# Half of an output product issued one round later, inside the gathers; row comparisons ahead of the token mixer; layer norm centred by TensorE

## The chip, the cores and the metric

The kernel runs on one NeuronCore of a Trainium2 chip. The metric is the time of one execution on the device in microseconds, as the median of several runs. Of TensorE, VectorE (DVE), ScalarE (ACT), GpSimd (POOL) and SyncE (SP), SP issues most DMA transfers; all five run their own instruction lists and meet only at semaphores.

## What is computed

One decoder layer over 8 sequences of 128 tokens with 256 channels, each of three parts followed by a residual sum and a layer norm (mean, variance, no weights). The reference, cut to what matters:

```python
# 1: gated scan over 4 x 512 tokens
gates, values = split(einsum('btc,dc->btd', x, W) + b)
hidden = associative_scan(g2*g1, g2*v1 + v2; sigmoid(gates), tanh(values))
x = layernorm(x + hidden)
# 2: WKV recurrence of x as key with ctx_2048 as value, carried (aa, bb, pp) along each sequence
x = layernorm(x + wkv(8, 128, 256, time_decay, time_first, x, ctx_2048))
# 3: product-key experts
h = silu(x @ W_up.T + b_up) @ W_down.T + b_down             # 256 -> 1024 -> 128
q = (h @ W_q.T).reshape(..., 2, 8 heads, 64)
scores, idx = top_k(einsum(q, keys), 8)                     # two halves, 45 keys each
sc, indices = top 8 of the 64 sums, per head                # expert = ix * 45 + iy
z = silu(einsum('btd,bthkd->bthk', h, down_embed[indices]) * softmax(sc))
x = layernorm(x + einsum('bthk,bthkd->btd', z, up_embed[indices]))
```

## The kernel before

The 8 sequences are taken in four groups of two (`GT` = 256 token columns), channels on partitions. A group passes through a *mixer* part and an *expert* part. Every engine has a list written out by hand, and the order in it is fixed by `one_round(experts, mixers, ahead)`: a round does the expert part of one group, the first half of the experts' search for the next (`mixers`), and the gated scan and WKV of the one after that (`ahead`). There are three rounds (the third without an `ahead`), a prologue and a tail for the last group. All is unrolled; the lists are ordinary Python loops.

TensorE's round is, in its order: `gather` 0 to 3 (L1139, one-hot rows against the table Z, 192 small bf16 matmuls each, filling one PSUM bank each), with `mean` and `var` (L1046, L1056) of the mixers' second layer norm between them; `up` 0 to 3 and `down` (the hidden layer); `sim` for two sequences; `attn` of the group ahead; eight `spread`s (L1155, weighted one-hots multiplied out) alternating with eight `turn`s (L1173, transposes); `z_step` 0 to 9 (L1122, the table Z of the next group in three bf16 parts, through a ring of four banks that ScalarE empties); between them `outp` 0 to 7 (L1183), the output product in eight parts of four f32 products, four parts for each sequence, in banks 0 and 1; and `slots`.

VectorE multiplies each gathered bank with the column one-hots (`gather`, L866), sums, weighs and builds `wcols` 0 to 3 (L894), which `spread`s 0/1, 2/3, 4/5, 6/7 read; finds the best eight of each head (`best`, L772); runs the scan, `choose1` to `choose4`, which end in the slots `bp` (L844); `wkv1` to `wkv3`, which end in the WKV output `y` (L770); the four comparisons `row` (L861) and `col`; and the last layer norm, `out_stats` and `out_norm` (L905, L910), which reads banks 0 and 1. Layer norm before: TensorE makes the mean with `mean_w` (1/256 everywhere) in half a bank, VectorE subtracts it (L695), ScalarE squares (L467), TensorE means the squares into the other half of the bank, ScalarE takes the root, VectorE the reciprocal (L702) and the product (L704).

SP sends `a16` to DRAM when `bp` is there and reads it back broadcast to all partitions as `oh_row`, four quarters (L321), transposes quarters 0 and 1 when their comparison is done and quarters 2 and 3 after the last gather (L332), and stores the output (L337). ScalarE also loads function tables when the function changes (square root, Silu, exponent). On the way, `wkv3` runs partly on GpSimd.

## Time and profile before

| what | value |
|---|---|
| median of 3 runs | 446.52 us (445.43 to 447.85) |
| the profiled execution | 447.92 us |
| its span, first to last instruction | 446.1 us |
| TensorE busy (matmuls) | 356.4 us, 80% |
| VectorE busy | 291.3 us, 65% |
| ScalarE busy | 174.7 us, 39% |
| TensorE's mean granted clock | 0.795 of full speed |
| instruction fetches, queue q8 | 44 packets, 0.72 MB |

The span is that of one execution under the profiler; all durations below come from it. A granted clock of 1.00 is 2.4 GHz and 0.50 is 1.2 GHz. "issue" as a releaser means that the profile shows nothing that the engine waited for. Matmuls have the line of the helper that records them (L1028), so they are told apart by their tiles. A row such as `201.38 3.39 PE ... x165` is a run of 165 equal instructions that starts at 201.38 us and lasts 3.39; an f32 product of 256 columns shows as two matmuls.

### The profile page before, as it was taken

How to read it: one execution, taken by the hardware profiler on the slowest of the kernel's cores; microseconds unless marked ns; L12 is line 12 of the kernel's file. 1: busy time of each engine (PE TensorE's matmuls, PEld its weight loads, DVE VectorE, ACT ScalarE, POOL GpSimd, SP SyncE). 2: the span in 40 equal slices, each digit the busy share in tenths (PEclk: the TensorE clock that was granted, in tenths of full speed). 3: DMA queues.
4: the chain of work that ended last, by engine and by line, in shares of the span. 5: the costliest groups of instructions: out<-in, count | busy, mean ns of one | idle time of the engine just before them, and what ended most of it. 6: DMA issues, size and time to landing. Idle time of an engine off the chain costs nothing.

```text
span 446.1 us, 12810 instructions
## 1 busy us (share of the span) xinstructions
PE 356.4 (80%) x5592; PEld 305.7 (69%) x5592; DVE 291.3 (65%) x949; ACT 174.7 (39%) x327; POOL 37.7 (8%) x38
## 2 busy tenths in 40 slices
PE   5440794294899988996899979998999699978885
PEld 4230482263788767995797767987986589878785
DVE  2279546997574489899580799899726972746101
ACT  2351154292012286771203466940134566401520
POOL 7005104001000000060000000130000000000000
PEclk9675589596556998997559989995579899955999
DMA  8900100008918200099219000594090007914600
GB/s 261 343 1 0 47 1 1 1 0 330 243 25 130 62 3 1 17 388 196 46 28 164 2 3 2 199 287 109 4 190 2 3 3 291 254 51 89 107 1 24
DMA packets 75783, 43.61 MB, mean 98 GB/s; under 512 B 68944, under 2 KB 72528, under 8 KB 73424
## 3 DMA queue, kind: packets, MB, share of 16 engines
q1 hardware_dynamic: 74672, 41.21, 37.1%
q0 software_dynamic: 480, 1.57, 1.6%
q8 instruction: 44, 0.72, 0.7%
q10 hardware_dynamic: 576, 0.01, 0.1%
q14 instruction: 11, 0.09, 0.1%
HBM read 24.83 MB, written 1.18 MB: 58 GB/s over the span
## 4 chain that ended last, share of the span: by engine, by line
PE 69%; DVE 15%; issue 6%; DMA 4%; ACT 4%; SPq 1%; DVEq 0%; ACTq 0%
PE bank L1028 50%; PE bank L1199 13%; DVE sidx L784 3%; PE bank L1118 2%; PE bank L1180 2%; DMA oh_row<-oh_row 2%; DVE sval L779 2%; SPq L332 1%; DMA oh_row<-a_scratch 1%; DVE bb L760 1%; DMA wa<-attn_WT 1%; PE bank L1195 1%; DVE wcol L899 1%; DVE rstd L702 1%; DVE y L716 1%
## 5 line engine op out<-in xcount | busy, mean ns | idle before, releaser
L1028 PE MATMUL bank<-Z,oh_row 128*64 128x16 bf16 x3072 | 81.9, 204 | 20.7 <-issue 13.9
L1028 PEld LDWEIGHTS bank<-Z,oh_row 128*64 128x64 bf16 x3072 | 79.6, 149 | 26.8 <-issue 26.6
L1199 PE MATMUL bank<-ue,A 128*128 128x256 f32 x256 | 61.5, 388 | 0.0
L1199 PEld LDWEIGHTS bank<-ue,A 128*128 128x128 f32 x256 | 59.0, 307 | 2.5
L533 ACT CAST Z<-bank 128x512 bf16<-128x512 f32 x96 | 50.3, 598 | 21.8 <-PE bank L1028 16.7
L1028 PE MATMUL bank<-hT,deT 128*128 128x256 f32 x128 | 36.4, 411 | 13.6 <-DVE sidx L784 13.6
L1028 PEld LDWEIGHTS bank<-hT,deT 128*128 128x128 f32 x128 | 31.5, 306 | 16.2 <-issue 15.5
L1028 PE MATMUL bank<-aa,wup 128*128 128x256 f32 x128 | 38.1, 468 | 0.5 <-DVE aa L704 0.5
L1028 PEld LDWEIGHTS bank<-aa,wup 128*128 128x128 f32 x128 | 30.5, 242 | 7.1 <-issue 1.2
L899 DVE TENSOR_TENSOR wcol<-oh_col,w 64x1536 bf16<-64x1536 bf16 x32 | 30.4, 951 | 7.3 <-PE bank L1028 6.9
L864 DVE TENSOR_SCALAR oh_row<-oh_row,row_id 128x4096 bf16<-128x4096 bf16 x16 | 23.9, 1516 | 16.5 <-DMA oh_row<-a_scratch 16.4
L1028 PE MATMUL bank<-y,mean_w 128*128 128x256 f32 x32 | 14.6, 605 | 22.7 <-DVE y L770 14.8
L563 ACT COPY AT<-bank 128x512 f32<-128x512 f32 x32 | 18.6, 588 | 21.3 <-PE bank L1028 21.3
L1028 PEld LDWEIGHTS bank<-y,mean_w 128*128 128x128 f32 x32 | 8.4, 290 | 25.9 <-issue 19.3
L1028 PE MATMUL bank<-xT,wa 128*128 128x256 f32 x64 | 19.2, 467 | 8.6 <-DMA wa<-attn_WT 5.5
L406 POOL TENSOR_TENSOR scr<-scr,vT 128x512 f32<-128x512 f32 x4 | 7.5, 1876 | 205.4 <-ACT scr L489 205.4
L1180 PE MATMUL bank<-ident,AT 128*128 128x128 f32 x128 | 22.8, 306 | 1.4 <-ACT A L567 0.8
L1028 PEld LDWEIGHTS bank<-xT,wa 128*128 128x128 f32 x64 | 15.2, 242 | 12.5 <-DMA wa<-attn_WT 5.5
L1028 PE MATMUL bank<-oh_row,wcol 128*32 128x128 bf16 x768 | 18.8, 258 | 6.0 <-issue 5.5
L784 DVE FIND_INDEX8 sidx<-sval,bank 128x8 uint32<-128x45 f32 x128 | 23.1, 204 | 0.0
L1028 PEld LDWEIGHTS bank<-oh_row,wcol 128*32 128x32 bf16 x768 | 16.2, 155 | 9.8 <-issue 8.0
L554 ACT ACTIVATE wr<-zs 128x64 f32<-128x64 f32 x8 | 2.0, 255 | 53.1 <-DVE zs L884 53.1
(152 smaller groups left out, 530.4 us busy)
## 6 DMA issues: line engine op xcount, KB each, us to landing
oh_row<-a_scratch SPq DMA_DIRECT2D x16, 1024.0 KB, 7.7
ue<-up_embed SPq DMA_DIRECT2D x1, 2048.0 KB, 11.8
wup<-W_upT SPq DMA_DIRECT2D x1, 1024.0 KB, 7.5
deT<-down_embed_T SPq DMA_DIRECT2D x1, 1024.0 KB, 7.2
out<-AT SPq DMA_DIRECT2D x4, 256.0 KB, 3.4
xT<-xT_in POOLq DMA_DIRECT2D x3, 256.0 KB, 7.8
vT<-ctxT_in POOLq DMA_DIRECT2D x3, 256.0 KB, 8.1
wa<-attn_WT SPq DMA_DIRECT2D x1, 512.0 KB, 4.2
```

Source lines behind the costliest of these rows:

```text
L332: sp.dma_start_transpose(oh_rowT[n], oh_row[:, n * QP:(n + 1) * QP, :].rearrange("p t s -> p (t s)")).then_inc(s_ohrT[n], 16)
L406: nc.gpsimd.tensor_tensor(num, ea[:, W:2 * W], vT[:, :, :].rearrange("p k t -> p (k t)"), ALU.mult)
L533: nc.scalar.copy(Z3[:, part, 2 * n:2 * n + 2, :].rearrange("p b t -> p (b t)"), ps_ring[n % 4][:, :]).then_inc(s_zpart[part], 1)
L563: nc.scalar.copy(AT[:, n % 2, :], ps_pair[n % 2][:, :]).then_inc(s_at, 1)
L779: last = nc.vector.max(sval[:, r, hf, h, :], ps[:, h * NK:(h + 1) * NK])
L784: last = nc.vector.max_index(sidx[:, r, hf, h, :], sval[:, r, hf, h, :], ps[:, h * NK:(h + 1) * NK])
L864: nc.vector.tensor_scalar(o, o, row_id[:, 0:1], None, ALU.is_equal).then_inc(s_ohr, 1)
L899: last = nc.vector.tensor_tensor(wcol[rows, n % 2, :, r * NB:(r + 1) * NB, :], oh_col[rows, :, c].unsqueeze(1).broadcast_to([SLOTS, 3, NB, ...
L1028: return nc.tensor.matmul(out_, lhsT, rhs, start=start, stop=stop)
L1118: nc.tensor.matmul(ps_ring[n % 4][:, :], neg_ident[:, :], Z3[:, part, 2 * n:2 * n + 2, :].rearrange("p b t -> p (b t)"), start=False, stop ...
L1180: last = nc.tensor.transpose(ps_turn[:, q * P:(q + 1) * P], AT[:, n % 2, q * P:(q + 1) * P], ident[:, :])
L1199: last = nc.tensor.matmul(ps_out[r][:, 0:D], A[:, r, b, :], ue[:, b, :], start=False, stop=b == NB - 1, skip_group_check=True)
```

## The change

Three things are done together.

- Of the eight output parts of a group, 0 to 3 stay between the z steps of their own round and 4 to 7 are issued in the next round (for the last but one group in the tail) between the gathers; the statistics, the norm and the store of that group move there too, and the gathers get other banks (3, 4, 2, 7), so that banks 0 and 1 stay with the output.
- VectorE does `best` 0 and 1 back to back, `wcols` 2 and 3 after them, and all four `row` comparisons before `wkv2` and `wkv3`. In the prologue `wkv2(1)` goes behind `choose4` and `wkv3(1)` behind the rows. Mean and variance of the group ahead go from between the spreads into the z steps, and `mean(mixers, 1)` behind gather 2. ScalarE's list follows.
- Layer norm is centred by TensorE: two weight matrices (1 − 1/256 on the diagonal and −1/256 elsewhere; −1/256 everywhere) give y − mean for both halves of the channels in a whole bank, from which ScalarE squares and VectorE multiplies; VectorE's subtraction and its semaphore `s_cen` are gone. The variance goes to another bank.

The diff, cut to its core:

```diff
-        ps_gather = (bank[6], bank[7], bank[2], bank[1])
+        ps_gather = (bank[3], bank[4], bank[2], bank[7])
         ps_ln = bank[5]
         ps_turn = bank[0]
+        ps_var = (bank[2][:, 0:GT], bank[6][:, 0:GT])
...
+                if not first_group(experts):
+                    store(experts - 1)
                 rows(mixers)
                 turn_rows(mixers, 0)
                 turn_rows(mixers, 1)
-                store(experts)
...
+            store(GROUPS - 2)
...
+            nc.gpsimd.memset(centre_off[:, :], -1.0 / D)
+            nc.gpsimd.memset(centre_own[:, :], -1.0 / D).then_inc(s_centre, 1)
+            pool.wait_ge(s_centre, 1)
+            nc.gpsimd.affine_select(out=centre_own[:, :], in_=centre_own[:, :], compare_op=ALU.not_equal,
+                                    fill=1.0 - 1.0 / D, base=0, pattern=[[-1, P]], channel_multiplier=1)
...
-                act.wait_ge(s_cen, g * 2 + n + 1)
+                act.wait_ge(s_mean, g * 2 + n + 1)
                 nc.scalar.activation(warm[:, 0:1], eps[:, 0:1], ACT.Sqrt)
-                nc.scalar.activation(sq[:, :, :], (x1, x2)[n][:, :, :], ACT.Square).then_inc(s_sq, 1)
+                nc.scalar.activation(sq[:, :, :], ps_ln[:, :].rearrange("p (k t) -> p k t", k=KC),
+                                     ACT.Square).then_inc(s_sq, 1)
 
             def var(g, n):
 
                 act.wait_ge(s_var, g * 2 + n + 1)
-                nc.scalar.activation(rstd[:, :], ps_ln[:, GT:2 * GT], ACT.Sqrt, bias=eps[:, 0:1]).then_inc(s_rstd, 1)
-                if n == 1 and not first_group(g):
-
-                    nc.scalar.activation(warm[:, 0:1], eps[:, 0:1], ACT.Silu)
+                nc.scalar.activation(rstd[:, :], ps_var[n], ACT.Sqrt, bias=eps[:, 0:1]).then_inc(s_rstd, 1)
+
+            def silu_table():
+                nc.scalar.activation(warm[:, 0:1], eps[:, 0:1], ACT.Silu)
...
                 mean(mixers, 1)
                 var(mixers, 1)
+                if not first_group(experts):
+                    out_stats(experts - 1)
+                silu_table()
                 weigh(experts, 0)
+                up(mixers, 0)
                 weigh(experts, 1)
-                for n in range(4):
+                for n in range(1, 4):
                     up(mixers, n)
                 down(mixers)
                 if ahead is not None:
                     attn(ahead)
                 spread(experts, 0)
-                for n in range(1, 6):
+                for n in range(1, 5):
                     spread(experts, n)
                     turned(experts, n - 1)
                 indices(mixers)
-                spread(experts, 6)
-                turned(experts, 5)
+                for n in range(5, NBANK):
+                    spread(experts, n)
+                    turned(experts, n - 1)
+                turned(experts, NBANK - 1)
+                z_step(mixers, 0)
+                z_step(mixers, 1)
                 if ahead is not None:
                     mean(ahead, 0)
-                spread(experts, 7)
-                turned(experts, 6)
+                z_step(mixers, 2)
                 if ahead is not None:
                     var(ahead, 0)
-                turned(experts, 7)
-                for i in range(4):
-                    z_step(mixers, i)
+                z_step(mixers, 3)
                 choose2(mixers)
+                z_step(mixers, 4)
                 keep(mixers)
-                z_step(mixers, 4)
+                z_step(mixers, 5)
+                z_step(mixers, 6)
                 if ahead is not None:
                     uk_sum(ahead)
-                z_step(mixers, 5)
+                for i in range(7, 10):
+                    z_step(mixers, i)
                 if ahead is not None:
                     wkv1(ahead)
-                for i in range(6, 8):
-                    z_step(mixers, i)
                 slots(mixers)
...
+            out_stats(GROUPS - 2)
+            silu_table()
...
-            def mean(g, n):
-                dve.wait_ge(s_mean, g * 2 + n + 1)
-                nc.vector.tensor_tensor((x1, x2)[n][:, :, :], y[:, :, :],
-                                        ps_ln[:, 0:GT].unsqueeze(1).broadcast_to([P, KC, GT]),
-                                        ALU.subtract).then_inc(s_cen, 1)
 
             def var(g, n):
                 d = (x1, x2)[n]
                 dve.wait_ge(s_rstd, g * 2 + n + 1)
                 (first_step, mix_step)[n](g, nc.vector.reciprocal(rstd[:, :], rstd[:, :]))
-                dve.wait_ge(s_cen, g * 2 + n + 1)
-                nc.vector.tensor_tensor(d[:, :, :], d[:, :, :], rstd[:, :].unsqueeze(1).broadcast_to([P, KC, GT]),
+                nc.vector.tensor_tensor(d[:, :, :], ps_ln[:, :].rearrange("p (k t) -> p k t", k=KC),
+                                        rstd[:, :].unsqueeze(1).broadcast_to([P, KC, GT]),
                                         ALU.mult).then_inc(s_ln, 1)
...
+                else:
+                    dve.wait_ge(s_mean, g * 2)
...
                 gather(experts, 0)
-                mean(mixers, 1)
                 gather_sum(experts, 0)
                 gather(experts, 1)
                 gather_sum(experts, 1)
                 weigh1(experts, 0)
                 var(mixers, 1)
-                weigh2(experts, 0)
                 gather(experts, 2)
                 gather_sum(experts, 2)
-                wcols(experts, 0)
-                wcols(experts, 1)
+                if not first_group(experts):
+                    out_stats(experts - 1, 0)
+                    out_stats(experts - 1, 1)
+                weigh2(experts, 0)
                 gather(experts, 3)
                 gather_sum(experts, 3)
                 weigh1(experts, 1)
+                if not first_group(experts):
+                    out_norms(experts - 1)
+                wcols(experts, 0)
                 weigh2(experts, 1)
+                wcols(experts, 1)
                 best(mixers, 0)
+                best(mixers, 1)
                 wcols(experts, 2)
-                best(mixers, 1)
+                wcols(experts, 3)
                 if ahead is not None:
                     scan(ahead)
-                wcols(experts, 3)
-                if ahead is not None:
-                    mean(ahead, 0)
                 choose1(mixers)
                 choose2(mixers)
-                if ahead is not None:
-                    var(ahead, 0)
                 choose3(mixers)
                 choose4(mixers)
                 if ahead is not None:
+                    var(ahead, 0)
                     wkv1(ahead)
+                for n in range(NQ):
+                    row(mixers, n)
+                if ahead is not None:
                     wkv2(ahead)
-                row(mixers, 0)
-                row(mixers, 1)
-                if ahead is not None:
                     wkv3(ahead)
-                row(mixers, 2)
-                row(mixers, 3)
                 col(mixers)
-                out_stats(experts, 0)
-                out_stats(experts, 1)
-                out_norm(experts, 0)
-                out_norm(experts, 1)
...
             wkv2(0)
             wkv3(0)
-            mean(0, 1)
-            dve.wait_ge(s_cen, 2)
             scan(1)
             var(0, 1)
-            mean(1, 0)
             var(1, 0)
             wkv1(1)
-            wkv2(1)
             best(0, 0)
             best(0, 1)
             choose1(0)
             choose2(0)
             choose3(0)
             choose4(0)
-            wkv3(1)
+            wkv2(1)
             for n in range(NQ):
                 row(0, n)
+            wkv3(1)
             col(0)
...
             weigh1(GROUPS - 1, 0)
+            out_stats(GROUPS - 2, 0)
+            out_stats(GROUPS - 2, 1)
+            out_norms(GROUPS - 2)
+            out_restart()
             weigh2(GROUPS - 1, 0)
+            gather(GROUPS - 1, 2)
+            gather_sum(GROUPS - 1, 2)
             wcols(GROUPS - 1, 0)
             wcols(GROUPS - 1, 1)
-            for n in range(2, NQ):
-                gather(GROUPS - 1, n)
-                gather_sum(GROUPS - 1, n)
+            gather(GROUPS - 1, 3)
+            gather_sum(GROUPS - 1, 3)
             weigh1(GROUPS - 1, 1)
...
-                for k in range(KC):
-                    last = mm(ps_ln[:, 0:GT], mean_w[:, :], y[:, k, :], k == 0, k == KC - 1)
+                for c in range(KC):
+                    for k in range(KC):
+                        last = mm(ps_ln[:, c * GT:(c + 1) * GT], (centre_own if k == c else centre_off)[:, :], y[:, k, :],
+                                  k == 0, k == KC - 1)
                 last.then_inc(s_mean, 1)
...
-                if j >= 2 and not first_group(g):
-
-                    pe.wait_ge(s_gused, (g - 1) * NQ + j - 1)
+                if j != 2 and not first_group(g):
+
+                    pe.wait_ge(s_gused, (g - 1) * NQ + (1, 2, 0, 4)[j])
...
+            def outp_of_last(g, n):
+
+                if not first_group(g):
+                    outp(g - 1, n)
+
             def one_round(experts, mixers, ahead):
 
 
                 gather(experts, 0)
+                outp_of_last(experts, 4)
+                gather(experts, 1)
+                outp_of_last(experts, 5)
+                gather(experts, 2)
                 mean(mixers, 1)
-                gather(experts, 1)
+                outp_of_last(experts, 6)
+                outp_of_last(experts, 7)
                 var(mixers, 1)
-                gather(experts, 2)
                 gather(experts, 3)
                 for j in range(4):
...
-                for n in range(1, 6):
+                for n in range(1, NBANK):
                     spread(experts, n)
                     turn(experts, n - 1)
+                z_step(mixers, 0)
+                turn(experts, NBANK - 1)
+                z_step(mixers, 1)
                 if ahead is not None:
                     mean(ahead, 0)
-                spread(experts, 6)
-                turn(experts, 5)
-                spread(experts, 7)
-                turn(experts, 6)
+                z_step(mixers, 2)
+                z_step(mixers, 3)
                 if ahead is not None:
                     var(ahead, 0)
-                z_step(mixers, 0)
-                turn(experts, 7)
-                z_step(mixers, 1)
-                for i in range(2, 7):
-                    z_step(mixers, i)
-                    outp(experts, i - 2)
+                outp(experts, 0)
+                z_step(mixers, 4)
+                z_step(mixers, 5)
+                outp(experts, 1)
+                z_step(mixers, 6)
+                z_step(mixers, 7)
+                outp(experts, 2)
+                z_step(mixers, 8)
+                z_step(mixers, 9)
+                outp(experts, 3)
                 slots(mixers)
-                for i in range(7, 10):
-                    z_step(mixers, i)
-                    outp(experts, i - 2)
...
             mean(0, 1)
             var(0, 1)
-            pe.wait_ge(s_rstd, 2)
+            up(0, 0)
             mean(1, 0)
-            up(0, 0)
             var(1, 0)
             for n in range(1, 4):
                 up(0, n)
             score_weights()
-            pe.wait_ge(s_rstd, 3)
+            pe.wait_ge(s_ln, 3)
             down(0)
...
             for n in range(NQ):
                 gather(GROUPS - 1, n)
+                outp(GROUPS - 2, n + 4)
```

## Rows read from the trace of the kernel before

**Rows 1.** The page: its head, and the instruction queue (packets, MB, share of 16 engines).
```profile
span 446.1 us, 12810 instructions
...
q8 instruction: 44, 0.72, 0.7%
```

**Rows 2.** TensorE's timeline, stage starts; columns: start us, us, engine, line, operation, count, [idle before].
```profile
107.65 4.49 PE L1028 MATMUL bank<-Z,oh_row 128*64 128x16 bf16 x162 [6.35 <-DVE oh_row L864]
...
149.41 2.69 PE L1028 MATMUL bank<-score_w,hT 128*128 128x360 f32 x8 [0.56 <-ACT hT L509]
...
201.38 3.39 PE L1028 MATMUL bank<-Z,oh_row 128*64 128x16 bf16 x165
...
245.08 2.69 PE L1028 MATMUL bank<-score_w,hT 128*128 128x360 f32 x8 [0.56 <-ACT hT L509]
...
297.05 3.46 PE L1028 MATMUL bank<-Z,oh_row 128*64 128x16 bf16 x168
...
336.86 2.69 PE L1028 MATMUL bank<-score_w,hT 128*128 128x360 f32 x8 [0.56 <-ACT hT L509]
...
383.57 4.01 PE L1028 MATMUL bank<-Z,oh_row 128*64 128x16 bf16 x197
```

**Rows 3.** TensorE's timeline, gathers of rounds 0 and 1 and of the tail.
```profile
125.81 10.05 PE L1028 MATMUL bank<-Z,oh_row 128*64 128x16 bf16 x359 [0.60 <-issue]
...
209.12 0.87 PE L1028 MATMUL bank<-Z,oh_row 128*64 128x16 bf16 x27 [4.34 <-issue]
...
388.64 3.11 PE L1028 MATMUL bank<-Z,oh_row 128*64 128x16 bf16 x128 [1.05 <-issue]
393.74 3.59 PE L1028 MATMUL bank<-Z,oh_row 128*64 128x16 bf16 x128 [1.99 <-issue]
```

**Rows 4.** Stretches of round 1: length, PE, PEld, DVE, ACT, POOL busy, clock, DMA.
```profile
209.10:231.50 22.40, 20.55 (x611) 18.73 (x610) 14.84 (x29) 3.16 (x7) 0.00 (x0) 0.50 0.31 59
231.50:236.20 4.70, 4.70 (x17) 3.77 (x14) 3.43 (x8) 1.08 (x3) 0.00 (x0) 0.50 0.82 152
236.20:251.10 14.90, 14.34 (x62) 11.42 (x61) 4.36 (x46) 3.84 (x10) 0.00 (x0) 1.00 0.57 94
```

**Rows 5.** TensorE's timeline: cold `up`, cold gathers 2 and 3, one warm output part.
```profile
53.54 3.75 PE L1028 MATMUL bank<-aa,wup 128*128 128x256 f32 x8 [0.53 <-DVE aa L704]
...
221.21 10.41 PE L1028 MATMUL bank<-Z,oh_row 128*64 128x16 bf16 x384
...
278.24 1.94 PE L1199 MATMUL bank<-ue,A 128*128 128x256 f32 x8
```

**Rows 6.** TensorE's timeline: mean and first z of round 1, spread 6 of round 2.
```profile
261.86 1.13 PE L1028 MATMUL bank<-y,mean_w 128*128 128x256 f32 x4 [1.82 <-DVE y L718]
...
269.97 1.04 PE L1028 MATMUL bank<-hT,deT 128*128 128x256 f32 x4
...
352.12 1.42 PE L1028 MATMUL bank<-oh_row,wcol 128*32 128x128 bf16 x48 [3.69 <-issue]
```

**Rows 7.** VectorE's timeline, rounds 1 and 2 (same columns).
```profile
221.83 1.75 DVE L702 RECIPROCAL rstd<-rstd 128x256 f32<-128x256 f32 x1 [0.51 <-ACT rstd L472]
...
253.02 1.92 DVE L899 TENSOR_TENSOR wcol<-oh_col,w 64x1536 bf16<-64x1536 bf16 x2 [1.44 <-PE bank L1028]
...
281.23 0.29 DVE L842 TENSOR_REDUCE esum<-esc 128x16 f32<-128x128 f32 x1 [1.66 <-ACT esc L544]
...
375.00 1.29 DVE L864 TENSOR_SCALAR oh_row<-oh_row,row_id 128x4096 bf16<-128x4096 bf16 x1 [6.35 <-DMA oh_row<-a_scratch]
```

**Rows 8.** TensorE's timeline, tail: last gathers, spread 0, first output matmuls.
```profile
397.74 9.20 PE L1028 MATMUL bank<-Z,oh_row 128*64 128x16 bf16 x315 [0.42 <-issue]
...
408.05 2.79 PE L1028 MATMUL bank<-oh_rowT,wcol 128*32 128x128 bf16 x96 [1.10 <-DVE AT L872]
...
425.73 1.16 PE L1195 MATMUL bank<-ident,x2keep 128*128 128x128 f32 x8 [0.67 <-ACT A L567]
```

**Rows 9.** VectorE's timeline, prologue: the second scan of `wkv2(1)`.
```profile
74.23 2.22 DVE L760 TENSOR_TENSOR_SCAN bb<-scr 128x512 f32<-128x512 f32 x1
```

44 lines of the change are left out of this document (22 added, 22 removed).

## The prediction

> **What bounds the kernel now.** I read the stage starts on TensorE first, then its idle gaps, then the granted clock by stretch, then VectorE's list. The span is 446.1 us [rows 1]. TensorE's stage starts [rows 2] cut it into a prologue (107.65), three rounds and a tail. In a round two legs alternate. The *gather leg* runs from gather 0 to `sim`: 41.8, 43.7 and 39.8 us. The *spread and z leg* runs from `sim` to the next gather 0: 52.0, 52.0 and 46.7. The tail, from gather 0 to the end, is 62.5. So the work is to price both legs, the prologue and the tail.
>
> The gather leg is bound by TensorE's instruction supply and clock. In round 1 gather 0 stops 165 matmuls in and waits 4.34 us for "issue"; in the tail two such gaps lie exactly 128 matmuls apart [rows 3]. The instruction queue moved 0.72 MB in 44 packets [rows 1], 16 KB each, and 128 matmuls with their loads are 256 instructions, so I read a gap as a late page of instructions. At gather speed, 3.39/165 = 20.5 ns a matmul [rows 2], a page lasts 2.6 us. The page that ended the gap at 209.12 could be asked for when the one before it began, and so took 2.6 + 4.34 = 7.0 us; the tail's took 2.6 + 1.05 = 3.7 and 3.1 + 1.99 = 5.1. In that gap the clock fell; it stayed at 0.50 from 209.1 to 236.2 through three gathers, mean and variance, and was 1.00 only after 4.7 us of `up` matmuls [rows 4]. A gather costs 3.9 us warm and 10.41/2 = 5.2 cold, an f32 matmul 0.22 warm (1.78 for eight) and 0.44 cold (3.54 for eight) [rows 5].
>
> The other leg is bound by VectorE's chain from `best` through `choose4` to the row broadcast, and by TensorE's product work: TensorE waits 1.82 us for the next group's scan before its mean [rows 6], and then for `wcols` 3, which VectorE has behind `best` 1.
>
> **The change, part by part.**
>
> *Spread and z leg, rounds 0 and 1.* Before, the first z matmul came at 269.97 [rows 6], 24.9 us after `sim`. After: `best` 0 and 1 take VectorE from +1.6 to +11.3, `wcols` 2 and 3 (1.92 each [rows 7]) to +15.2. Spread 4 waits for `wcols` 2 until +13.3, about 1.5 us; ScalarE's four index copies now stand between turn 3 and spread 5 and hold the turns by about 2. No mean, variance or scan wait is left there, so z starts near +20.9: 4.0 us gained. The z stretch was 297.05 − 269.97 = 27.1. It loses four output parts (−7.1) and takes in the mean, now eight matmuls (+1.8), and the variance (+0.9): 22.7. ScalarE carries 24 casts, two table loads, squares and exponents in it, with the second table load before the exponent that `choose4` waits for (it waited 1.66 already [rows 7]); laid end to end it costs TensorE about 1 more: 23.8. Sum +44.7 against 52.0, −7.3. The rows keep up: `bp` at +34.0, the broadcast 6.4 later [rows 7], row 0 compared by +43.4 behind `wkv1`. `wkv2`, `wkv3` and `col` now stand behind all four rows, so `y` is ready only 15.6 us into the gather leg, before its mean in any of the cases below but the fastest.
>
> *Same leg, round 2.* No attention covers `best`: spread 4 waits about 5 us for `wcols` 2 where spread 6 waited 3.69 for `wcols` 3 (put down to "issue" [rows 6]). z starts at +20.9, and without the mean, variance and scan gather 0 follows at +42.3, held by ScalarE's casts and not by TensorE: 46.7 becomes 42.3, −4.4, though 7.1 of product left.
>
> *Gather leg, round 0.* Nothing is held back yet. Before, mean and variance ran inside the page waits: when the page came at 125.81, 359 matmuls of gathers were left and both were done [rows 3]. After, gathers 0 to 2 run alone, reach the same matmul with the same page, and mean (3.8 cold), the wait for the squares (1.0) and the variance (2.1) follow bare: +6.9, less 0.5 of a gap: +6.4.
>
> *Gather leg, rounds 1 and 2.* Four output parts come in: 7.1 warm, 14.2 cold. Counting matmuls (192 a gather, 8 an output part), the page boundary in gather 0 falls about 177 in, so gather 0 still stops, 3.6 us after it starts; the transposes, issued as row 0 is compared, start 1.3 us before it. With a page of 5 to 7 us the stop lasts 2 to 3.4 us, and the clock falls as it did. If it stays down until the mean, variance ends at +34.4. Then a chain decides, not TensorE: `rstd` 0.5, reciprocal 1.75 [rows 7] and product 0.7, gather 2 and sum 1.7, two output statistics 1.2, root 0.35, Silu table 1.5, weigh 0.25, `weigh2` 0.9, gather 3 and sum 1.75, `weigh1` and weigh 0.55, three Silus 2.55, last `down` 1.1, `hT` 0.5: an estimate of 15.3, so `sim` at +49.7. If the first cold output part brings the clock back, variance ends at 27.5 and `sim` is at +42.8. The mean's or the variance's four cold matmuls between gathers (1.8 us each) did not bring it back, 4.7 us of `up` did [rows 4]; a cold output part, 3.54, lies between. I take the middle, 46.3 and 46.0: +2.6 and +6.2.
>
> *Tail.* Four output parts of the last-but-one group are laid between the gathers, whose last ended 23.4 us in [rows 8]: with them 27 if the clock is soon back, 35 cold, I take 31. What I hold to be the largest term is a wait: VectorE has `out_stats(GROUPS-2, 1)` ahead of `weigh2(0)`, gathers 2 and 3 and all `wcols`, and it waits for output part 7, which TensorE issues last, after gather 3. Spread 0 waits for VectorE's gather 3. So after part 7: statistics, root and norm 2.35, Silu table and weigh (partly beside them) to 2.85, `weigh2` to 3.8, gather 2 to 5.55, two `wcols` to 9.4, gather 3 to 10.5. TensorE stands 10.5 us where it stood 1.10 [rows 8]. Spreads and turns then take 16.7 (17.7 before, from 408.05 to 425.73; the transposes no longer hold them), and the end from 425.73 is 20.4 as before. 31 + 27.2 + 20.4 = 78.6 against 62.5: +16.1. Queued behind this wait are also the store on SP and ScalarE's first spread copy.
>
> *Prologue and centring.* Each mean is eight matmuls for four (+1.8 cold) and saves VectorE's subtraction and its hop (0.9): +1 us twice in the chain. Mean (1,0) no longer hides in the wait ahead of `up(0,0)`, since it overwrites the whole bank: with its squares' wait about +2.6. `sim` moves by some 5.3 us. But `best` did not start at `sim`: `wkv2(1)` held VectorE to 76.45 [rows 9], and it now stands behind `choose4`. First scores at 76.8: +0.4 in all, −1 to +2 by the clock. The two fills and the select on GpSimd, a microsecond at the start, lie under the weight load.
>
> **Sum.** +0.4 + 6.4 − 7.3 + 2.6 − 7.3 + 6.2 − 4.4 + 16.1 = +12.7 on the span, 458.8. The profiled execution took 447.92, 1.8 more than its span and 1.4 above the median 446.52; on the median the forecast is 459.2.
>
> **Rivals.**
> - *Pages come in time (faster).* The place is the page boundary in gather 0; it decides if an output part between gathers (16 instructions in 1.8 us) lets the next page land before it is needed, from page times under about 3 us. Then the clock holds: variance ends at +22, `sim` at +37.4 in rounds 1 and 2 (−8.9 and −8.6 against the forecast), the tail's gathers take 24.5 (−6.5): 435.2. Against it: every page in the gathers took 3.7 us or more, and the boundary lies before the first output part. The Trainium skill's page "Runtime: NRT & Kernel Launch" (Instruction fetch mechanics) says the next 16 KiB block is fetched while the current one runs and that this is hidden by the pace of issue. By that rule the gaps would be something else, and the change would be on this rival's side; the 128-matmul spacing [rows 3] speaks against the word hidden.
> - *Clock back at the first output part.* Rounds 1 and 2 give 3.5 us each back, the tail 4: 448.2. No row shows 3.5 us of dense cold work among gathers.
> - *Cold until the mean everywhere*: +3.4, +3.5 and +4: 470.
> - *The comparison doesn't come earlier*: ScalarE's exponent or the broadcast holds `bp` where it was, and the −7.3 fall away: about 474.
>
> **How the numbers follow.** Forecast (452 to 466) 0.53, pages in time 0.17, clock back early 0.14, cold 0.12, no earlier comparison 0.04. Faster by over 0.5% (about what a measurement of this kernel tells from no change, below 444.3): the second case and a little of the third, 0.18. Within 0.5%: 0.10. Slower: 0.72. The range reaches down through the early-clock case to 441 and up past the cold one to 472; most of the faster case and the last are left out.
>
> **What would show it.** Right: VectorE idle before `out_stats` in the tail with TensorE idle about 10 us before spread 0; an "issue" gap inside gather 0 of rounds 1 and 2 and the clock at 0.50 after it; `sim` to gather 0 near 45 us. Wrong: a gather leg near 37 us at clock 1.00, or spread 0 right behind output part 7.

## The result

The changed kernel is slower, by less than forecast. Its nine executions have a median of 455.53 us (449.05 to 460.10) against 446.14 (443.66 to 447.85) for the kernel before; the ratio is 1.011, 95% interval 1.006 to 1.016. Two more comparisons of the unaltered changed kernel, further down, gave 1.025 (1.014 to 1.036) and 1.022 (1.016 to 1.027), with medians of 457.72 and 454.39. The forecast was 459.2 (441 to 472). The nine executions of the changed kernel spread over 11 us, those of before over 4; the ratio leaves out the four of the nine that lie over 1.5% above the fastest, so it is smaller than that of the two medians (1.021).

Three executions of the changed kernel were profiled. Their stages, from the stage starts on TensorE as in [rows 2], in us:

| stage | before | forecast | first profile | second | third |
|---|---|---|---|---|---|
| prologue | 107.65 | +0.4 | 106.08 | 110.08 | 109.12 |
| gather leg, round 0 | 41.8 | +6.4 | 42.61 | 44.52 | 42.37 |
| spread and z leg, round 0 | 52.0 | −7.3 | 43.81 | 43.85 | 43.80 |
| gather leg, round 1 | 43.7 | +2.6 | 47.70 | 45.96 | 47.13 |
| spread and z leg, round 1 | 52.0 | −7.3 | 43.81 | 43.83 | 43.85 |
| gather leg, round 2 | 39.8 | +6.2 | 45.36 | 48.33 | 45.33 |
| spread and z leg, round 2 | 46.7 | −4.4 | 42.16 | 42.16 | 42.17 |
| tail | 62.5 | +16.1 | 75.37 | 75.67 | 75.73 |
| span | 446.1 | +12.7 | 446.9 | 454.4 | 449.5 |

The spread-and-z legs repeat to 0.05 us. What differs between executions is the prologue and the gather legs. (The first and third profiles are among the shortest executions of their sets, so the spans are below the medians.)

The page of the first profile, its head and the instruction queue (packets, MB, share), answering [rows 1]:

```profile
span 446.9 us, 12857 instructions
...
q8 instruction: 44, 0.72, 0.7%
```

As many packets of instructions are fetched as before; the mean granted clock is 0.849 where it was 0.795. TensorE's timeline, round 0's gather leg (columns: start us, us, engine, line, operation, count, [idle before, releaser]); these answer [rows 2], [rows 3] and [rows 5]:

```profile
106.08 4.18 PE L1040 MATMUL bank<-Z,oh_row 128*64 128x16 bf16 x150 [5.03 <-DVE oh_row L876]
111.90 3.59 PE L1040 MATMUL bank<-Z,oh_row 128*64 128x16 bf16 x128 [1.64 <-issue]
117.82 3.59 PE L1040 MATMUL bank<-Z,oh_row 128*64 128x16 bf16 x128 [2.33 <-issue]
123.47 4.75 PE L1040 MATMUL bank<-Z,oh_row 128*64 128x16 bf16 x170 [2.06 <-issue]
128.15 1.22 PE L1040 MATMUL bank<-y,centre_own 128*128 128x256 f32 x2
129.16 1.91 PE L1040 MATMUL bank<-y,centre_off 128*128 128x256 f32 x4
130.87 0.86 PE L1040 MATMUL bank<-y,centre_own 128*128 128x256 f32 x2
132.50 1.13 PE L1040 MATMUL bank<-sq,mean_w 128*128 128x256 f32 x4 [0.78 <-ACT sq L478]
133.56 3.99 PE L1040 MATMUL bank<-Z,oh_row 128*64 128x16 bf16 x192
137.48 7.19 PE L1040 MATMUL bank<-aa,wup 128*128 128x256 f32 x32
```

Gathers 0 to 2 stop every 128 matmuls; mean and variance then come bare, as forecast. But the last pair of the mean's matmuls takes 0.86 and not 1.22, the variance 1.13 and not 2.1, and `up` 7.19 where it took 9.60: the clock is back before gather 3. The line of `up` in round 0 before:

```profile
135.79 9.60 PE L1028 MATMUL bank<-aa,wup 128*128 128x256 f32 x32
```

The same in round 1, and in the tail up to spread 0, which answers [rows 8]:

```profile
192.50 3.63 PE L1040 MATMUL bank<-Z,oh_row 128*64 128x16 bf16 x178
199.56 0.55 PE L1040 MATMUL bank<-Z,oh_row 128*64 128x16 bf16 x14 [3.43 <-issue]
...
398.22 3.38 PE L1213 MATMUL bank<-ue,A 128*128 128x256 f32 x8
411.87 2.79 PE L1040 MATMUL bank<-oh_rowT,wcol 128*32 128x128 bf16 x96 [10.28 <-DVE AT L884]
```

The stop in gather 0 comes after 178 matmuls and lasts 3.43 us (forecast 177 and 2 to 3.4). TensorE stands 10.28 us ahead of spread 0 (forecast 10.5). VectorE's timeline shows why, in the same columns:

```profile
401.63 0.43 DVE L919 BATCH_NORM_STATS2 stats<-bank 128x6 f32<-128x256 f32 x1 [14.60 <-PE bank L1213]
402.84 0.99 DVE L929 TENSOR_SCALAR AT<-bank,mv,vo 128x256 f32<-128x256 f32 x2
405.28 1.01 DVE L884 TENSOR_TENSOR zsel<-bank,oh_col 128x512 f32<-128x512 f32 x1
406.92 3.86 DVE L911 TENSOR_TENSOR wcol<-oh_col,w 64x1536 bf16<-64x1536 bf16 x4
410.81 1.01 DVE L884 TENSOR_TENSOR AT<-bank,oh_col 128x512 f32<-128x512 f32 x1
```

It waits 14.60 us for output part 7, and statistics, norm, `weigh2`, gather 2, two `wcols` and gather 3 all follow one after another.

### The profile page after: what moved, and what is told of

Read it like the earlier page. It is cut to its first block, busy times and chain, and to the rows that moved or that the text cites. A ratio compares the mean times of both kernels' runs of the same rounds, so it can differ in the third digit from the quotient of the medians.

```text
span 446.9 us, 12857 instructions
## 1 busy us (share of the span) xinstructions
PE 349.6 (78%) x5624; PEld 296.9 (66%) x5624; DVE 283.6 (63%) x941; ACT 172.4 (39%) x328; POOL 35.7 (8%) x41
## 4 chain that ended last, share of the span: by engine, by line
PE 67%; DVE 13%; ACT 9%; issue 8%; DMA 2%; DVEq 0%; SPq 0%
PE bank L1040 46%; PE bank L1213 14%; PE bank L1194 3%; ACT Z L545 2%; PE bank L1132 2%; DVE sidx L796 1%; ACT scr L534 1%; DVE rstd L712 1%; DMA oh_row<-a_scratch 1%; DMA wa<-attn_WT 1%; PE bank L1209 1%; DVE wcol L911 1%; DVE sval L791 1%; DVE scr L779 1%; ACT AT L575 1%
## 5 line engine op out<-in xcount | busy, mean ns | idle before, releaser
L1040 PE MATMUL bank<-Z,oh_row 128*64 128x16 bf16 x3072 | 70.0, 208 | 20.4 <-issue 15.4
L1040 PEld LDWEIGHTS bank<-Z,oh_row 128*64 128x64 bf16 x3072 | 67.6, 130 | 25.3 <-issue 25.3
L1213 PE MATMUL bank<-ue,A 128*128 128x256 f32 x256 | 70.9, 431 | 0.9 <-issue 0.9
L1213 PEld LDWEIGHTS bank<-ue,A 128*128 128x128 f32 x256 | 62.9, 311 | 5.4 <-issue 1.2
L712 DVE RECIPROCAL rstd<-rstd 128x256 f32<-128x256 f32 x8 | 14.0, 1751 | 43.7 <-ACT rstd L484 43.7
L1040 PE MATMUL bank<-aa,wup 128*128 128x256 f32 x128 | 32.5, 412 | 3.5 <-DVE aa L713 3.2
L1040 PEld LDWEIGHTS bank<-aa,wup 128*128 128x128 f32 x128 | 25.9, 206 | 8.9 <-issue 4.1
L1040 PE MATMUL bank<-y,centre_own 128*128 128x256 f32 x32 | 13.7, 520 | 18.5 <-DVE y L782 14.8
L1040 PE MATMUL bank<-oh_rowT,wcol 128*32 128x128 bf16 x768 | 16.4, 243 | 10.3 <-DVE AT L884 10.3
L1040 PEld LDWEIGHTS bank<-oh_rowT,wcol 128*32 128x32 bf16 x768 | 14.6, 155 | 13.1 <-DVE AT L884 10.6
```

The lines of the kernel that those rows point to most:

```text
L712: (first_step, mix_step)[n](g, nc.vector.reciprocal(rstd[:, :], rstd[:, :]))
L1040: return nc.tensor.matmul(out_, lhsT, rhs, start=start, stop=stop)
L1213: last = nc.tensor.matmul(ps_out[r][:, 0:D], A[:, r, b, :], ue[:, b, :], start=False, stop=b == NB - 1, skip_group_check=True)
```

## The experiments

All are edits of the changed kernel. The stages of each profiled execution, read like those above ("z" is the spread and z leg), with its span and the ratio to the kernel before:

| kernel | prologue | gather 0 | z 0 | gather 1 | z 1 | gather 2 | z 2 | tail | span | ratio (95%) |
|---|---|---|---|---|---|---|---|---|---|---|
| tail order | 108.96 | 42.42 | 43.86 | 47.64 | 43.86 | 45.30 | 42.16 | 67.20 | 441.4 | 0.997 (0.992–1.002) |
| last kept | 109.09 | 42.53 | 43.83 | 45.02 | 43.80 | 45.00 | 48.73 | 64.80 | 442.8 | 1.007 (1.002–1.012) |
| mean only | 105.93 | 47.26 | 43.55 | 46.27 | 43.55 | 45.79 | 42.17 | 75.68 | 450.2 | 1.008 (1.003–1.013) |
| mean only, again | 105.33 | 47.49 | 43.52 | 43.52 | 43.57 | 41.62 | 42.19 | 79.26 | 446.5 | 1.012 (1.008–1.016) |
| late transposes | 104.23 | 38.73 | 46.08 | 48.77 | 49.17 | 43.31 | 45.99 | 78.62 | 454.9 | 1.012 (1.002–1.021) |
| none held | 106.06 | 42.86 | 50.37 | 38.99 | 50.36 | 38.32 | 48.75 | 66.19 | 441.9 | 1.000 (0.995–1.006) |
| none held, transposes at the gather | 108.08 | 44.27 | 50.37 | 44.37 | 50.35 | 43.23 | 48.69 | 65.14 | 454.5 | 1.024 (1.016–1.031) |
| three parts ahead | 107.80 | 47.80 | 43.82 | 45.49 | 43.84 | 47.62 | 42.19 | 70.94 | 449.5 | 0.994 (0.989–0.999) |
| three parts, bank, `wcols` | 110.05 | 44.42 | 43.79 | 45.33 | 43.84 | 45.10 | 41.02 | 68.95 | 442.5 | 0.989 (0.984–0.994) |
| the same, transposes after gather 0 | 106.20 | 42.79 | 43.82 | 48.40 | 43.84 | 48.51 | 40.47 | 68.17 | 442.2 | 1.000 (0.996–1.004) |

### The changed kernel again

> The changed kernel once more, unaltered, beside the others, with another profiled execution. Theory (its executions differ in whether the granted clock comes back at the held output parts of rounds 1 and 2 and of the tail): the legs of round 0, and all spread-and-z legs, agree within 0.5 us with the first profile, and a longer execution has its extra time in the gather legs of rounds 1 and 2, in the tail's gathers and in the prologue's loads. Rival (something else, the same everywhere): all stages are longer by the same share. Median of its runs 450 to 458.

The second profile (454.4 against 446.9 of the first) has its extra time where the theory put it, and at one place more: prologue +4.0, gather legs +1.9, −1.7 and +3.0, tail +0.3, z legs within 0.04. Round 0's leg was to agree within 0.5 and does not: `up` took 8.87 us there for 7.19, the clock having fallen once more. Its third execution under the profiler stands with the centring, below.

### The tail's order

```diff
-            out_stats(GROUPS - 2, 0)
-            out_stats(GROUPS - 2, 1)
-            out_norms(GROUPS - 2)
-            out_restart()
             weigh2(GROUPS - 1, 0)
...
             weigh2(GROUPS - 1, 1)
+            out_stats(GROUPS - 2, 0)
+            out_stats(GROUPS - 2, 1)
+            out_norms(GROUPS - 2)
+            out_restart()
             wcols(GROUPS - 1, 2)
...
-        ob = AT[:, 0, :].rearrange("p (r d) -> p r d", r=PAR)
+        ob = sb("ob", [P, PAR, D], F32)
```

(ScalarE's root goes behind its two `weigh`, and its first spread copy no longer waits for the store.)

> Of the changed kernel only the tail is reordered: VectorE takes the last-but-one group's output statistics and norm after the last `weigh2` and ahead of `wcols` 2, ScalarE takes its root after the two `weigh`, and the normed output has a buffer of its own, so that the first spread copy needn't wait for its store. Theory (a queue on VectorE): the 10.28 us that TensorE waits before spread 0 were gathers 2 and 3, `weigh2` and two `wcols` standing behind statistics that waited for output part 7; they now run beside the held parts, the wait falls under 1.5 us, the tail goes from 75.4 to 66 to 68 us and the whole is 8 to 9.5 us shorter than the changed kernel. Rival (the next wait takes its place): the norm now stands ahead of `wcols` 2, and spread 1 and spread 4 wait for it and the clock falls again in the tail: 4 us or less come back.

The tail fell from 75.37 to 67.20, and the ratio to 0.997: the whole loss of the change. TensorE's timeline at that place:

```profile
400.61 3.47 PE L1210 MATMUL bank<-ue,A 128*128 128x256 f32 x8
404.01 1.01 PE L1037 MATMUL bank<-oh_rowT,wcol 128*32 128x128 bf16 x48
406.83 1.43 PE L1037 MATMUL bank<-oh_rowT,wcol 128*32 128x128 bf16 x48 [1.82 <-DVE ob L926]
```

Spread 0 follows output part 7 without a wait. Of the rival a little is true: spread 1 now waits 1.82 us for the norm. The queue on VectorE is shown: 8.2 us of the tail go with its order, and with the buffer and ScalarE's order that it needs.

### The last group's parts kept in their round

```diff
+                if experts == GROUPS - 2:
+                    for n in range(6):
+                        outp(experts, n)
+                        z_step(mixers, 4 + n)
+                    outp(experts, 6)
+                    outp(experts, 7)
...
             for n in range(NQ):
                 gather(GROUPS - 1, n)
-                outp(GROUPS - 2, n + 4)
```

> Of the changed kernel only the last-but-one group is treated otherwise: its output parts 4 to 7 are not held back into the tail but run in its own round among the z steps, and its store is issued ahead of the last two transposes. Rounds 0 and 1 still hold theirs back. Theory (the tail is where holding back is dear, since there no layer norm, `up` or attention lies between the gathers): the tail goes from 75.4 back to 62 to 64 us, the last round's spread-and-z leg from 42.2 to 45 to 49 (four warm parts, 1.78 each, partly under ScalarE's casts): 6 to 10 us shorter than the changed kernel in all. Rival (the product costs the same wherever it lies): the leg takes the whole 7.1 and more for ScalarE's waits, and the tail's gathers come no faster, with the clock down: 3 us or less.

The tail fell by 10.6 to 64.80, and the leg of round 2 grew by 6.57 to 48.73. Net 4.0, between the theory's 6 and the rival's 3: in the z leg the parts cost 6.57 of their 7.1. That is more than they cost in a tail whose order is right: there tail and leg together are 67.20 + 42.16 = 109.4, here 113.5.

### The centring undone

```diff
-                for c in range(KC):
-                    for k in range(KC):
-                        last = mm(ps_ln[:, c * GT:(c + 1) * GT], (centre_own if k == c else centre_off)[:, :], y[:, k, :],
-                                  k == 0, k == KC - 1)
+                for k in range(KC):
+                    last = mm(ps_ln[:, 0:GT], mean_w[:, :], y[:, k, :], k == 0, k == KC - 1)
```

(and VectorE's subtraction back, ScalarE's squares from its result)

> Of the changed kernel only the centring is undone: TensorE forms the mean again with two matmul passes (four, instead of the sixteen that write a whole bank), VectorE subtracts it, ScalarE squares VectorE's result; places in the order stay. Theory (the dense matmuls pay by the clock): in round 0 the bare mean brought the granted clock back at 131.4 us, ahead of gather 3 and `up`; without it `up` runs cold again, 9.6 instead of 7.2 us, and gather 3 5.2 instead of 4.0; round 0's gather leg goes from 42.6 to 45 to 47, the other two stay within 1.5, the prologue within 1.5: 2 to 5 us longer than the changed kernel. Rival (centring is only a price): every mean in the chain gets some 1 us shorter and none gets a slower clock: 3 to 7 us shorter.

> The changed kernel, unaltered, beside the one with the centring undone, on one chip. If the centring is worth its clock: its median is 2 to 5 us below the other's, and round 0's gather leg is 42 to 45 us. If the centring is only a price: its median is 3 to 7 above the other's, and round 0's gather leg is now short, now long.

> The changed kernel with only the centring undone, a second time, for more executions. Theory (dense matmuls pay by the clock): round 0's gather leg is 46 to 48 us again, with `up` at 9.5 to 10.1, and the median 2 to 5 above the changed kernel's. Rival (a price of about 1 us for each mean in the chain, prologue, rounds 1 and 2, and the leg of round 0 was chance): the median is 3 to 7 below it.

(The new mean is eight matmuls, not the sixteen of the first of these texts.)

Round 0's gather leg was 47.26 and 47.49 us, with `up` at 10.05 and 10.00, as the theory had it. Stretches of TensorE in the second of these, round 0: gathers 0 to 2, mean and variance, gather 3, `up` (columns: stretch; length; busy us and count of PE, PEld, DVE, ACT, POOL; granted clock; DMA share; GB/s):

```profile
105.40:128.00 22.60, 16.14 (x577) 15.73 (x577) 14.79 (x17) 0.00 (x0) 0.74 (x1) 0.50 0.83 201
128.00:133.60 5.60, 4.06 (x11) 2.33 (x10) 0.69 (x1) 0.72 (x2) 0.00 (x0) 0.50 0.01 3
133.60:138.80 5.20, 5.20 (x193) 5.18 (x192) 4.46 (x7) 2.12 (x4) 0.00 (x0) 0.50 0.02 3
138.80:148.60 9.80, 9.80 (x36) 8.14 (x33) 6.86 (x13) 2.66 (x7) 0.00 (x0) 0.71 1.04 165
```

and in the changed kernel's first profile, gathers 0 to 2, mean, variance and gather 3, `up`:

```profile
106.10:128.10 22.00, 15.97 (x576) 15.69 (x576) 14.76 (x17) 0.00 (x0) 0.74 (x1) 0.50 0.84 210
128.10:131.70 3.60, 3.60 (x13) 2.54 (x9) 0.00 (x0) 0.00 (x0) 0.00 (x0) 0.54 0.00 0
132.50:137.50 5.00, 5.00 (x197) 4.56 (x197) 3.28 (x3) 2.13 (x4) 0.00 (x0) 1.00 0.01 3
137.50:144.50 7.00, 7.00 (x36) 6.15 (x33) 6.58 (x16) 2.66 (x7) 0.00 (x0) 1.00 1.02 149
```

In both the gathers ran at 0.50 (1.2 GHz). After four matmuls of a mean, a wait and four of a variance the clock was still 0.50; after eight dense ones it was 1.00 (2.4 GHz). It doesn't always come: in the kernel with three parts ahead (451.80 us in that execution, its median is 444.93) the same mean was followed by a cold variance (2.08), and that leg took 47.80.

In the sum the theory falls all the same. On one chip the centring undone had a median of 452.14 and 1.012 (1.008 to 1.016) against 454.39 and 1.022 (1.016 to 1.027) for the changed kernel; the first pair, 1.008 and 1.011, shows nothing. By these two pairs the centring costs 1 to 4 us in all, with 5 us of gain in round 0 in it. Where the price lies is less clear: the two prologues (105.93, 105.33) are short, but prologues with the centring ran from 104.23 to 110.08; rounds 1 and 2 of the second profile are 3.6 and 3.7 short, those of the first are not.

### The transposes of quarters 0 and 1 after the gathers

```diff
-                if n < 2:
+                if n < 2 and g == GROUPS - 1:
                     sp.wait_ge(s_ohr, g * NQ + n + 1)
                 else:
                     sp.wait_ge(s_g, g * NQ + NQ + BASE)
```

> Of the changed kernel only the DMA transposes of the first two quarters of one-hot rows are moved, in rounds 0 to 2: they are issued when the round's four gathers have ended and not as the rows are compared (the tail's stay). Theory (the late page): the 3.4 us stop in gather 0 is a page of instructions that the transposes' traffic delays; without them the stop falls to 1.4 us or less as the tail's smaller ones, the clock holds or comes back sooner, rounds 1 and 2 save 4 to 9 us each in the gather leg, the whole 8 to 18; spread 0 waits at most 2 us for the transposes, which take some 13.7 us for two. Rival (the stop has nothing to do with the transposes): it stays at 3 us or more, the clock falls at the same place, and the whole is within 2 us, or longer by what spread 0 then waits.

The stops shrink, though not to the 1.4 us of the theory, and the sum fails. Rounds 0 and 1, TensorE's timeline:

```profile
104.23 4.18 PE L1040 MATMUL bank<-Z,oh_row 128*64 128x16 bf16 x150 [5.36 <-DVE oh_row L876]
110.54 11.93 PE L1040 MATMUL bank<-Z,oh_row 128*64 128x16 bf16 x426 [2.13 <-issue]
...
189.04 3.63 PE L1040 MATMUL bank<-Z,oh_row 128*64 128x16 bf16 x178
194.45 0.55 PE L1040 MATMUL bank<-Z,oh_row 128*64 128x16 bf16 x14 [1.78 <-issue]
```

In round 0 the second and third stop (2.33 and 2.06) are gone and the leg is 38.73, 3.9 less; in round 1 the stop fell from 3.43 to 1.78. The 426 matmuls of round 0 that follow the one stop are dense for 11.93 us, and the granted clock is 0.50 over all of it. The clock still fell in round 1 (its leg 48.77), and with the transposes now beside the spreads the z legs are 2.3 to 5.4 longer (in round 0 spread 3 stops 2.01 us for "issue"). The ratio is no better than the change's.

### No part held back, and the transposes at the gather

```diff
                 gather(experts, 0)
-                outp_of_last(experts, 4)
                 gather(experts, 1)
-                outp_of_last(experts, 5)
...
+                for n in range(6):
+                    outp(experts, n)
+                    z_step(mixers, 4 + n)
...
```

> Of the changed kernel the holding back is undone in all rounds: output parts 4 to 7 run in their own round among the z steps, none lies between gathers; the centring and the order on VectorE stay. Theory (the gathers run at the pace at which instructions arrive, not of TensorE, so that output parts between them cost little): gathers 0 to 2 of round 1 take 22 us without parts as they took 22 with two of them, the gather legs of rounds 1 and 2 fall only from 47.7 and 45.4 to 42.5 to 45, while the spread-and-z legs grow by 6 to 7 each in rounds 0 to 2 and the tail falls by 10 to 11: 1 to 5 us longer than the changed kernel, 5 to 8 longer than the one that undoes it for the last group alone. Rival (a part costs the same wherever it lies, or more with the clock down): the gather legs fall by 7 to 10 each, and the whole is 8 to 13 shorter than the changed kernel.

The rival holds: the gather legs fell by 8.7 and 7.0, not by 0.4 to 5, and the median by 10.0 us against the changed kernel on the same chip (447.69 and 457.72). The three z legs grew by 6.6 each and the tail fell by 9.2. Ratio 1.000. So holding back saves 19.7 us in the z legs and costs 15.7 in the gather legs and 9.2 in the tail, and the other two parts of the change come to nothing together. But are 15.7 the parts' own price? In this kernel the transposes start 5.7 us ahead of gather 0 (193.58 on SP, 199.29 on TensorE), in the changed one 1.0 us (191.51 and 192.50). The next kernel is the same with that alone altered:

```diff
                 if n < 2:
+                    if 0 < g < GROUPS - 1:
+                        sp.wait_ge(s_abpT, g + 1 + BASE)
                     sp.wait_ge(s_ohr, g * NQ + n + 1)
```

> The kernel in which no output part is held back, and the transposes of rounds 1 and 2 issued only when TensorE has turned the slots, its last work ahead of gather 0: they start with the gathers, as they do where parts are held back, and not 5.7 us ahead of them. Theory (part of what held-back parts seem to cost in the gather legs is that the shorter z leg brings gather 0 up to the transposes, whose traffic delays the pages of instructions): the first two stops, 0.98 and 1.24 in round 1 and 0.51 and 1.51 in round 2, grow to 4 us or more together in each, the gather legs from 39.0 and 38.3 to 41 to 44, the whole by 4 to 9. Rival (the stops go by where the pages end, and the parts themselves cost the time): legs and whole within 1.5.

The legs grew by 5.4 and 4.9, to 44.37 and 43.23, and the ratio from 1.000 to 1.024. Round 1, none held (SyncE's transposes, then TensorE's gathers):

```profile
193.58 11.15 SPq L336 DMA_TRANSPOSE oh_rowT<-oh_row  x2
...
199.29 3.01 PE L1040 MATMUL bank<-Z,oh_row 128*64 128x16 bf16 x146
203.28 3.59 PE L1040 MATMUL bank<-Z,oh_row 128*64 128x16 bf16 x128 [0.98 <-issue]
208.11 8.86 PE L1040 MATMUL bank<-Z,oh_row 128*64 128x16 bf16 x302 [1.24 <-issue]
```

and with the transposes at the gather:

```profile
202.82 13.60 SPq L338 DMA_TRANSPOSE oh_rowT<-oh_row  x2
...
202.72 5.53 PE L1042 MATMUL bank<-Z,oh_row 128*64 128x16 bf16 x274
211.49 3.59 PE L1042 MATMUL bank<-Z,oh_row 128*64 128x16 bf16 x128 [3.24 <-issue]
220.43 3.59 PE L1042 MATMUL bank<-Z,oh_row 128*64 128x16 bf16 x128 [5.35 <-issue]
224.71 1.40 PE L1042 MATMUL bank<-Z,oh_row 128*64 128x16 bf16 x46 [0.69 <-issue]
```

The same 576 matmuls, stopped for 2.2 us in one and 9.3 in the other. In round 2 the stops grew only from 2.0 to 4.8; there the clock made up the rest, since the same bare mean did not bring it back:

```profile
316.14 1.22 PE L1042 MATMUL bank<-y,centre_own 128*128 128x256 f32 x2
317.15 1.91 PE L1042 MATMUL bank<-y,centre_off 128*128 128x256 f32 x4
318.86 1.06 PE L1042 MATMUL bank<-y,centre_own 128*128 128x256 f32 x2
320.70 2.08 PE L1042 MATMUL bank<-sq,mean_w 128*128 128x256 f32 x4 [0.78 <-ACT sq L480]
```

So of the 8.7 and 7.0 us that the held parts seem to cost, an estimated 5.4 and 4.9 come from the shorter z leg bringing gather 0 up to the transposes, and 3.3 and 2.1 from the four parts themselves, where the z leg pays 6.6. That takes the two to add up, which no run shows, and it takes the gather legs of one profile, where three profiles of the changed kernel differ by 1.7 and 3.0.

### Three parts ahead of the mean, then a bank and `wcols`

```diff
                 outp_of_last(experts, 4)
+                outp_of_last(experts, 5)
                 gather(experts, 1)
-                outp_of_last(experts, 5)
+                outp_of_last(experts, 6)
                 gather(experts, 2)
                 mean(mixers, 1)
-                outp_of_last(experts, 6)
                 outp_of_last(experts, 7)
```

> The changed kernel with the tail's order mended (as in the first experiment), and three of the four held output parts ahead of the mean in rounds 1 and 2 instead of two: parts 4 and 5 after gather 0, part 6 after gather 1, part 7 between mean and variance. Theory (instructions arrive late and parts fill the time): from gather 0 to the mean stays at 22 to 23.5 us, mean to `sim` falls by 1.5 to 2.3 us, so each of the two gather legs by 1 to 2.3, in all 2 to 4.5 less than with the tail's order alone. Rival (the parts are paid in full there): gather 0 to mean grows by 1.8 to 3.5, the legs stay or grow by 1.

(The mended tail is in this kernel too.) The ratio is 0.994 (0.989 to 0.999), 0.3% below the tail's order alone, and the intervals overlap. In the profiled execution, one of the longest of twelve, round 1's leg was 2.2 shorter and round 2's 2.3 longer; not settled.

```diff
+            return (bank[2], ps_ln) if g == GROUPS - 1 else ps_pair
...
                 best(mixers, 0)
+                if ahead is None:
+                    wcols(experts, 2)
                 best(mixers, 1)
```

> As the one with three held parts ahead of the mean, and two more: in the tail the odd spreads write the bank that layer norm no longer needs, so that spread 1 does not wait for the last norm; in the last round, where no attention covers `best`, `wcols` 2 comes between the two `best`. Theory: the 1.8 us wait ahead of spread 1 in the tail goes (-1.5 to -2), the 5 us wait ahead of spread 4 of round 2 falls under 1.5 and the leg by 1.5 to 3.5, in all 3 to 5.5 below the one with three held parts. Rival (the comparison is the later one): `best` 1 and all that follows it come 1.9 us later and hold gather 0 of the tail: the leg shortens by under 1.

The best of all: median 442.42, ratio 0.989 (0.984 to 0.994), 1.1% faster than the kernel before; against the two kernels that it builds on (0.997 and 0.994) the intervals still touch. The wait ahead of spread 1 is gone, and 0.75 of it is back ahead of the first turn, which writes the bank that the norm reads. The leg of round 2 fell by 1.2, between the two expectations: spread 4 waits 0.33, but spread 6 now waits 3.70, put down to "issue", with `wcols` 3 standing behind `best` 1 on VectorE.

Last, from this kernel, the transposes of rounds 1 and 2 behind gather 0, and all three parts there beside them (the diff is against the changed kernel):

```diff
                 if n < 2:
+                    if 0 < g < GROUPS - 1:
+                        sp.wait_ge(s_g, g * NQ + 1 + BASE)
                     sp.wait_ge(s_ohr, g * NQ + n + 1)
...
                 outp_of_last(experts, 4)
+                outp_of_last(experts, 5)
+                outp_of_last(experts, 6)
                 gather(experts, 1)
...
```

> The kernel with three held parts ahead of the mean, the tail's order mended, the free bank and the early `wcols`; in rounds 1 and 2 the transposes are issued when gather 0 has ended, and the three parts lie together behind gather 0, beside them. Theory (late pages under the transposes): the stop inside gather 0 falls from 3.3 and 3.5 us to 1.8, the gather legs by 1.5 to 3.5 each, the whole by 3 to 6. Rival (the traffic only moves on): gathers 1 and 2 stop by as much more, and the whole is within 1.5.

The rival: the traffic only moves on. The stop in gather 0 fell to 1.41 in round 1, and in gather 1 a stop of 2.42 came instead. The clock had come back over the three parts (0.92 from 206.1 to 210.7 us) and fell again in that stop; it was 0.50 through gather 2 and all eight matmuls of the mean. The legs were 48.40 and 48.51, and the whole went back to 1.000, further than the 1.5 us that the rival allowed.

## Why the prediction came out as it did

**The sign and the map were right, one term was badly mis-sized.** By the medians of three sets the change costs 8.6 to 11.6 us of the 12.7 forecast, by the first ratio (1.011) some 5. The stages show where the rest went. Taking the third profile, the errors are: prologue +1.1, gather leg of round 0 −5.8, z legs −0.9, −0.8 and −0.1, gather legs of rounds 1 and 2 +0.8 and −0.7, tail −2.9; in all −9.3, of which two terms make 8.7. That is a short execution; in the second profile, a longer one, the same two terms are off by −3.6 and −3.0, the others add up to +2.2, and the whole is off by −4.4.

**Round 0's gather leg (+6.4, measured +0.85, +2.8 and +0.6).** The failed step is the sum "mean 3.8, wait 1.0, variance 2.1, less 0.5": it prices the variance cold and puts at nothing what comes behind it, so gather 3 and `up` (9.60 us) are kept as cold as they were before. All three ran at 1.00 in the first and third profiles. The prediction priced the mean at 3.8 us cold, and in the next paragraph held 3.54 us of dense f32 work, an output part, to be able to bring the clock back, without seeing that the new mean is just such a stretch. With the mean undone the leg came to 47.26 and 47.49, +5.5 and +5.7, near the figure for a kernel without the centring, though its sum had the longer mean in it. Eight dense matmuls for four cost 1.5 us there and gave back 2.8 in `up`, 1.3 in gather 3 and 0.9 in the variance, and the wait for the squares was 0.8 shorter.

**The tail (+16.1, measured +12.8 to +13.2).** The wait was right to 0.2 us (10.5 and 10.28), and so was its cause, which the first experiment took away. Mis-sized was what follows: 14.7 us from spread 0 to the output for 16.7, with the clock at 1.00 from the first turn on (414.6 to 426.6 us; before, 0.91 over 411.0 to 425.7), and 30.1 for the gathers and parts where 31 stood.

**Gather legs of rounds 1 and 2 (+2.6 and +6.2; +2.3 to +4.0 and +5.5 to +8.5).** Right in size, and in the place of the stop. Between the cold and the early clock the middle was taken; in the first profile the clock did come back at the first held part (0.55 over it, 1.00 over gather 1) and fell again in gather 2. What the prediction saw but did not price by itself is that the transposes start with gather 0 because the z leg is shorter: that was worth 5 us a round in the kernel without held parts.

**Spread and z legs (−7.3, −7.3, −4.4; −8.2, −8.1, −4.5).** Right. In the first profile z starts 20.6 us after `sim` (20.9 stood) and takes 23.2 (23.8): by the prediction's sum ScalarE's casts then cost TensorE some 0.5 rather than 1.

**Prologue (+0.4; −1.6, +2.4, +1.5).** Right on the mean, but this stage moves by 4.0 us between executions whose prologue is the same (106.06 to 110.08): the first matmul started at 5.28 us in one profile and 6.81 in another, and the first 16 matmuls took 5.30 us in the first profile and 6.32 in the third. One profile of before could not show that.

**Rivals.** "Pages in time" did not come about: the stops of 3.4 us stayed. The Trainium skill's page "Runtime: NRT & Kernel Launch" (Instruction fetch mechanics) says that the next block is fetched while the current one runs and that the pace of issue hides this; if the stops are late pages, as the spacing of 128 matmuls suggests, the pair of runs above, 2.2 against 9.3 us of stops for the same matmuls, decides against the word hidden. "Clock back at the first output part" holds in round 1 of the first and third profiles and gives less than the 3.5 us supposed, because the clock falls again. "Cold until the mean everywhere" did not come about (gather 1 of round 1 at 1.00), and the z legs shortened as forecast, so the comparison did come earlier.

So it came out on the side that had 0.72, inside the range; the point is 0.3% above the longest of the three medians, 457.72, and 1.8% above 446.14 x 1.011 = 451.0.

## What to carry to other kernels

Work that is moved to where an engine stands still may pull forward what made it stand: here a shorter z leg brought the gathers up to the DMA transposes, and by the pair of runs without held parts that cost some 10 of the 13 us that the z legs of rounds 0 and 1 had saved. Before pricing a wait on one resource, look what else the wait's end now meets, and price each by a run that moves that alone. An in-order queue with one late operand in front (VectorE's statistics in the tail) was the cheapest thing to mend here: 8 us for a changed order.

## What the runs showed of the hardware

- DMA transposes beside the gathers lengthen TensorE's stops for "issue": in rounds 1 and 2 the gathers stopped for 2.2 and 2.0 us when the transposes of two quarters (11.15 and 10.86 us on SP's queue) began 5.7 us ahead of them, and for 9.3 and 4.8 when they began with them. That the stops are late instructions is read from their spacing (128 matmuls in round 0 of the changed kernel); no run shows a fetch that came late.
- In round 0, eight dense f32 matmuls (3.6 us, behind 18 to 23 us of gathers at 0.50) brought the granted clock to 1.00 in ten of eleven profiled executions of kernels with the centring; four, a wait of 1.5 us and four more did not in two of two. It is no rule for other places: behind the same eight in round 2 of the kernel without held parts and with the transposes at the gather, the clock was still 0.50.
- Gathers of 16 columns did not bring the clock back, and it fell in them, though TensorE was busy. In round 0 they began at 0.50 and stayed there (15.97 us busy of 22.00; with late transposes 11.93 us without a stop). In round 2 of the first profile the clock fell inside gather 1, in which TensorE does not stop: 1.00 from 295.3 to 298.3 us, 0.69 to 299.2, 0.50 over the next 2 us.
